# One stage of a perceiver kernel: weights and turned context laid out by the host, both precision parts of the context made by GpSimd, the bias sum in PSUM, two buffers for stored weights

### What does this kernel compute?

```python
# x (4,128,128), ctx (4,2048,128), dist (4,128,2048); L = 4 layers, 16 heads of 64, K = 32
for i in range(4):                                     # cross attention; src = ctx
    q = einsum('bfd,dnh->bfnh', norm(x), Wq[i]) * 64 ** -0.5
    k = einsum('btd,dnh->btnh', src, Wk[i])
    v = einsum('btd,dnh->btnh', src, Wv[i])
    qs_bias = (relu(dist[..., None] @ Wth[i] + bth[i]) @ Wto[i] + bto[i])[..., 0]
    logits = einsum('btnh,bfnh->bnft', k, q) + mask + qs_bias[:, None]
    x = x + einsum('bnft,btnh->bfnh', softmax(logits), v) @ Wo[i]
    x = x + relu(norm(x) @ Wf1[i] + bf1[i]) @ Wf2[i] + bf2[i]
# then x + norm(x), a causal self-attention block, and 8 experts with the best 2 weighted
```

### Which lines change?

The host lays the arrays out: all four head weights in one array per layer, already turned, so that the merges read them as they land; the context both natural and turned; the small weights of the bias network as one row; the bias of the hidden layer by columns. The kernel no longer turns weights, context or that bias on TensorE. GpSimd makes both 16-bit parts of the natural and of the turned context. The running sum of the first bias lies in four banks of PSUM, and the merges go round the other four. The relu units are written to the loop's own `unit` buffers. The merged weights of odd and even layers lie in different buffers, and the last pair (layer 0) is not stored. The side rows are loaded from ScalarE's queue. The diff, cut to its core:

```diff
-        raw = sbuf(tmp, "raw", [128, 2, 4 * NH * HD])
-        ctx_n = sbuf(tmp, "ctx_n", [128, NB, 128])
-        bias_sum = sbuf(tmp, "bias_sum", [128, T])
-        first_unit = sbuf(tmp, "first_unit", [128, 2, T])
-        w_t = sbuf(tmp, "w_t", [128, 3, NH // 2, 128])
-        bf1_rows = sbuf(tmp, "bf1_rows", [L * FC, 128])
-        ps = psum(tmp, "ps_pro", [128, 8, 512])
+        raw = sbuf(tmp, "raw", [128, 2, 4, PAIRS, 128])
+        ctx_in_rows = sbuf(tmp, "ctx_in_rows", [128, 2, T])
+        w_other = sbuf(tmp, "w_other", [128, 2, NH, 128])
+        ps = psum(tmp, "ps_pro", [128, RING, 512])
+        ps_bias = psum(tmp, "ps_bias", [128, T])
...
         fills = []
         for i in range(L):
-            fills += [("turn_w", i, w, c) for w in range(3) for c in range(2)]
-            fills += [("turn_c", i, 0, c) for c in range(4)]
             fills += [("merge", i, w, c) for w in range(2) for c in range(4)]
-        fills += [("turn_b", 0, 0, 0), ("turn_x", 0, 0, 0)] + [("query", 0, 0, c) for c in range(3)]
+            if i == 1:
+                fills += [("turn_x", 0, 0, 0)]
+        fills += [("query", 0, 0, c) for c in range(3)]
         where = {f: i for i, f in enumerate(fills)}
 
-        split = [f[0] in ("turn_c", "query") for f in fills]
-        by_vector = [split[i] or i % 5 == 1 for i in range(len(fills))]
+        split = [f[0] == "query" for f in fills]
+        by_vector = [split[i] or i % 4 == 1 for i in range(len(fills))]
 
         def emptied(eng, i):
 
             eng.wait_ge(emptied_v if by_vector[i] else emptied_a, by_vector[:i + 1].count(by_vector[i]))
+
+        def merged(i, w):
+
+            return (w_score, w_value)[w][:, :, :] if i % 2 else w_other[:, w, :, :]
+
+        def due(n, k):
+
+            return n * (K - 6) < (k - 4) * len(fills)
-                    sp.dma_start(dst[L - 1 - i], (w_score, w_value)[w][:, :, :]).then_inc(merged_out[w], 16)
-            gw = gw_all[:, :].rearrange("p (l n) -> p l n", l=L)
...
-                sp.dma_start(gw[:, :, n * K:(n + 1) * K], src.unsqueeze(0).to_broadcast([128, L, K])).then_inc(gw_in, 16)
-            for l in range(L):
-                sp.dma_start(gw[:, l, 3 * K:3 * K + 1], a["L0_xattn_bto"][l:l + 1, :].to_broadcast([128, 1])).then_inc(gw_in, 16)
-            sp.dma_start(side[:, 0:T], v["side_dram"][0]).then_inc(side_in[0], 16)
+                    sp.dma_start(dst[L - 1 - i], merged(i, w)).then_inc(merged_out[w][i % 2], 16)
+            def weights(i):
+
+                if i >= 2:
+                    sp.wait_ge(filled, where[("merge", i - 2, 1, 3)] + 1)
+                sp.dma_start(raw[:, i % 2, :, :, :].rearrange("p w c d -> p (w c d)"),
+                             a["head_weights"][L - 1 - i]).then_inc(raw_in[i % 2], 16)
+
+            def context(i, w):
+
+                if i:
+                    sp.wait_ge((lower_ctx, lower_turned_ctx)[w], i)
+                sp.dma_start(ctx_in_rows[:, w, :], v["ctx_dram"][B - 1 - i, w]).then_inc(ctx_in[w], 16)
+
+            def parts(i):
+
+                sp.wait_ge(lower_ctx, i + 1)
+                sp.dma_start(parts_dram[B - 1 - i], ctx_h[:, 1 - i % 2, :, :, :]).then_inc(parts_out[i % 2], 16)
+
+            sp.dma_start(gw_all[:, :], a["side_weights"].to_broadcast([128, L * 4 * K])).then_inc(gw_in, 16)
             sp.dma_start(x_all[:, :, :], v["x_dram"]).then_inc(x_in, 16)
+            sp.dma_start(bf1_t[:, :], a["bf1_columns"]).then_inc(bf1_in, 16)
             sp.dma_start(mask[:, :], v["mask_dram"][0:1, :].to_broadcast([128, T])).then_inc(mask_loaded, 16)
-            sp.dma_start(bf1_rows[:, :], a["L0_xattn_bf1"].rearrange("l (c p) -> (l c) p", p=128)).then_inc(bf1_in, 16)
-            for i in range(L):
-                lay = L - 1 - i
-                if i >= 2:
-                    store(i - 2)
-
-                    sp.wait_ge(filled, where[("merge", i - 2, 1, 3)] + 1)
-                for w in range(3):
-                    sp.dma_start(raw[:, i % 2, w * 1024:(w + 1) * 1024], weights[w][lay]).then_inc(raw_in[i % 2], 16)
-                sp.dma_start(raw[:, i % 2, 3072:4096].rearrange("p (c d) -> p c d", d=128), wo_dram[lay]).then_inc(raw_in[i % 2], 16)
-                if i >= 1:
-                    sp.wait_ge(filled, where[("turn_c", i - 1, 0, 3)] + 1)
-                    sp.wait_ge(lower_ctx, i)
-                    sp.dma_start(parts_dram[B - i], ctx_h[:, 0, :, :, :]).then_inc(parts_out, 16)
-                sp.dma_start(ctx_n[:, :, :], v["ctx_dram"][B - 1 - i]).then_inc(ctx_in, 16)
-                if i == 1:
-
-                    sp.wait_ge(mask_used, 1)
-                    sp.dma_start(mask[:, :], v["mask_dram"][1:2, :].to_broadcast([128, T])).then_inc(mask_loaded, 16)
-                    sp.dma_start(side[:, T:2 * T], v["side_dram"][1]).then_inc(side_in[1], 16)
-            for i in (2, 3):
-                store(i)
-            sp.wait_ge(lower_ctx, B)
-            sp.dma_start(parts_dram[0], ctx_h[:, 0, :, :, :]).then_inc(parts_out, 16)
-            sp.wait_ge(parts_out, 16 * B)
+            context(0, 0)
+            weights(0)
+            context(0, 1)
+            weights(1)
+            context(1, 0)
+            context(1, 1)
+            parts(0)
+            sp.wait_ge(mask_used, 1)
+            sp.dma_start(mask[:, :], v["mask_dram"][1:2, :].to_broadcast([128, T])).then_inc(mask_loaded, 16)
+            context(2, 0)
+            store(0)
+            weights(2)
+            context(2, 1)
+            parts(1)
+            sp.dma_start(side[:, T:2 * T], v["side_dram"][1]).then_inc(side_in[1], 16)
+            context(3, 0)
+            store(1)
+            weights(3)
+            context(3, 1)
+            parts(2)
+            parts(3)
+            store(2)
+            for i in range(2):
+                sp.wait_ge(parts_out[i], 32)
             sp.wait_ge(side_in[1], 16)
             for w in range(2):
-                sp.wait_ge(merged_out[w], 16 * L)
+                sp.wait_ge(merged_out[w][0], 32)
+                sp.wait_ge(merged_out[w][1], 16)
+            sp.wait_ge(bf1_in, 16)
...
-            def split_ctx(i):
-
-                pool.wait_ge(ctx_in, 16 * (i + 1))
-                if i >= 1:
-                    pool.wait_ge(parts_out, 16 * i)
-                pool.tensor_copy(ctx_h[:, 0, 0, :, :], ctx_n[:, :, :]).then_inc(upper_ctx, 1)
+            def split_natural(i):
+
+                par = 1 - i % 2
+                pool.wait_ge(ctx_in[0], 16 * (i + 1))
+                if i >= 2:
+                    pool.wait_ge(parts_out[i % 2], 16)
+                src = ctx_in_rows[:, 0, :].rearrange("p (k d) -> p k d", d=128)
+                pool.tensor_copy(ctx_h[:, par, 0, :, :], src).then_inc(upper_ctx, 1)
                 pool.wait_ge(upper_ctx, i + 1)
-                pool.tensor_tensor(ctx_h[:, 0, 1, :, :], ctx_n[:, :, :], ctx_h[:, 0, 0, :, :], ALU.subtract).then_inc(lower_ctx, 1)
+                pool.tensor_tensor(ctx_h[:, par, 1, :, :], src, ctx_h[:, par, 0, :, :], ALU.subtract).then_inc(lower_ctx, 1)
+
+            def split_turned(i):
+
+                lo = (B - 1 - i) * T
+                pool.wait_ge(ctx_in[1], 16 * (i + 1))
+                pool.tensor_copy(ctx_t[:, 0, lo:lo + T], ctx_in_rows[:, 1, :]).then_inc(upper_turned_ctx, 1)
+                pool.wait_ge(upper_turned_ctx, i + 1)
+                pool.tensor_tensor(ctx_t[:, 1, lo:lo + T], ctx_in_rows[:, 1, :], ctx_t[:, 0, lo:lo + T],
+                                   ALU.subtract).then_inc(lower_turned_ctx, 1)
 
             pool.wait_ge(rows, 1)
             pool.tensor_tensor(rdev[:, :], dev[:, :], half[:, 1:2].to_broadcast([128, B]), ALU.pow).then_inc(powed, 1)
             add_bto(0)
-            split_ctx(0)
+            split_natural(0)
             pool.wait_ge(rows, 2)
             pool.tensor_tensor(dev[:, 0:1], moments[:, 0, 1:2], half[:, 0:1], ALU.pow).then_inc(powed, 1)
-            split_ctx(1)
+            split_turned(0)
+            split_natural(1)
+            split_turned(1)
             add_bto(1)
-            for i in range(2, B):
-                split_ctx(i)
+            split_natural(2)
+            split_turned(2)
+            split_natural(3)
+            split_turned(3)
...
-                    emptied(pe, n - 8)
-                bank = ps[:, n % 8, :]
-                if what == "turn_w":
+                if n >= RING:
+                    emptied(pe, n - RING)
+                bank = ps[:, n % RING, :]
...
-                        for k in range(6):
-                            emptied(pe, where[("turn_w", i, k // 2, k % 2)])
+                        pe.wait_ge(raw_in[i % 2], 16 * (i // 2 + 1))
...
+                        mm = pe.matmul(bank[:, k * 128:(k + 1) * 128], raw[rows_, i % 2, 2 * w, pair, :],
+                                       raw[rows_, i % 2, 2 * w + 1, pair, :], start=True, stop=True)
...
+                    eng.wait_ge(merged_out[w][i % 2], 16)
...
```

(116 more changed lines are left out.)

### What did one profiled run look like?

One profiled execution on the slowest core, in us unless ns is written; L12 is line 12 of the kernel. 1 busy time (PEld: TensorE's weight loads), 2 busy tenths in 40 slices (PEclk: granted clock), 3 DMA queues, 4 the chain that ended last, 5 costly groups with the idle time before them and its releaser, 6 DMA issues. The chain is left out here.

```text
span 2172.6 us, 34414 instructions
## 1 busy us (share of the span) xinstructions
PE 1956.2 (90%) x12305; PEld 1292.6 (59%) x12305; DVE 1911.6 (88%) x2880; ACT 1779.9 (82%) x1752; POOL 1777.8 (82%) x1025
## 2 busy tenths in 40 slices
PE   3769989998999999998999999989998999997789
PEld 3745556565656566655656565656565666665577
DVE  6989999999999999999999999999998999742541
ACT  5778989898989899988989898989898999632343
POOL 3428989999999989998989899999999899996200
PEclk8578999999999999999999999999999999998789
DMA  6738999989999999989999998999999989896300
GB/s 206 272 110 157 168 187 170 182 167 184 184 186 188 176 184 168 186 166 174 170 201 171 190 174 180 169 181 184 188 188 169 183 149 171 158 159 111 88 1 6
DMA packets 1100893, 359.02 MB, mean 165 GB/s; under 512 B 1075310, under 2 KB 1087284, under 8 KB 1092404
## 3 DMA queue, kind: packets, MB, share of 16 engines
q1 hardware_dynamic: 1096316, 356.61, 83.2%
q10 hardware_dynamic: 4408, 0.22, 0.1%
HBM read 75.47 MB, written 12.85 MB: 41 GB/s over the span
## 5 line engine op out<-in xcount | busy, mean ns | idle before, releaser
L503 ACT ACTIVATE unit<-side,gw_all 128x2048 f32<-128x2048 f32 x480 | 1003.4, 2091 | 149.3 <-DVE ps_g L602 146.2
L293 POOL TENSOR_TENSOR part<-probs,part 128x1024 f16<-128x1024 f32 x512 | 1105.7, 2181 | 20.5 <-DMA probs_t<-part 1.3
L602 DVE SCALAR_TENSOR_TENSOR ps_g<-unit,gw_all,ps_g 128x1536 f32<-128x1536 f32 x450 | 937.0, 2082 | 0.0
L404 PE MATMUL ps_u<-probs_t,ctx_h 128*128 128x256 f16 x6144 | 758.4, 274 | 44.0 <-DMA probs_t<-part 43.0
L381 PE MATMUL ps_s<-ctx_t,q_t 128*128 128x512 f16 x2976 | 732.5, 382 | 65.3 <-DVE tops L640 62.4
L404 PEld LDWEIGHTS ps_u<-probs_t,ctx_h 128*128 128x128 f16 x6144 | 597.8, 98 | 235.8 <-issue 76.6
L640 DVE CUSTOM_DVE_ANT_0 probs<-ps_s,bias 128x1024 f32<-128x1024 f32 x496 | 605.4, 1220 | 34.9 <-issue 29.4
L284 POOL CAST part<-probs 128x2048 f16<-128x2048 f32 x256 | 484.4, 1892 | 98.5 <-ACT probs L558 91.9
L381 PEld LDWEIGHTS ps_s<-ctx_t,q_t 128*128 128x128 f16 x2976 | 273.1, 98 | 476.7 <-DVE tops L640 178.1
L558 ACT ACTIVATE probs<-probs,negmax 128x2048 f32<-128x2048 f32 x256 | 510.7, 1995 | 39.7 <-DVE negmax L673 39.6
L417 PE MATMUL ps_g<-unit,diag 128*128 128x512 f32 x450 | 233.3, 600 | 5.7 <-DVE ps_g L602 5.7
(11 more groups left out here) (199 smaller groups left out, 1373.3 us busy)
## 6 DMA issues: line engine op xcount, KB each, us to landing
side<-in_fside_BxSxS SPq DMA_DIRECT2D x16, 1024.0 KB, 7.2
mask<-in_mask_Bx1x1xS_ff SPq DMA_DIRECT2D x16, 1024.0 KB, 6.6
ctx_h<-ctx_parts SPq DMA_DIRECT2D x15, 1024.0 KB, 6.2
probs_t<-part SPq DMA_TRANSPOSE x512, 4.5
ctx_parts<-ctx_h SPq DMA_DIRECT2D x4, 1024.0 KB, 6.7
score_weights<-w_score SPq DMA_DIRECT2D x4, 1024.0 KB, 4.4
value_weights<-w_value SPq DMA_DIRECT2D x4, 1024.0 KB, 4.8
w<-in_L_ffn_w SPq DMA_DIRECT2D x16, 256.0 KB
```

What stands on the lines that cost most here:

```text
L293: pool.tensor_tensor(part[:, j % 2, 1, lo:hi], probs[:, j % 2, lo:hi], part[:, j % 2, 0, lo:hi], ALU.subtract).then_inc(done, 1)
L404: mm = pe.matmul(out, ctx_h[:, of % 2, c_part, k, :], probs_t[:, pair % 2, p_part, k, :, :].rearrange("p h f -> p (h f)"), start=k == 0 an ...
L503: act.activation(unit[:, m % 2, :], side[:, lo:lo + T], ACT.Relu, scale=gw(to, k), bias=gw(to, K + k)).then_inc(unit_ready, 1)
L602: dve.scalar_tensor_tensor(out=bias[:, 1 - par, :] if m == K - 1 else ps_g[:, 0:hi], in0=unit[:, m % 2, 0:hi], scalar=gw(s + 1, 2 * K + m) ...
```

### What were the times without the change?

| what | value |
|---|---|
| measured, median of 3 runs | 2178.43 us |
| profiled execution | 2174.42 us |
| its span | 2172.6 us |
| VectorE busy | 1911.6 us (88%) |
| GpSimd busy | 1777.8 us (82%) |
| preparation, last VectorE instruction | 137.8 to 140.2 us |
| first 170 us: merge evictions by VectorE | 7, 0.68 us each |
| first 170 us: evictions of turned weights by VectorE | 5, 3.4 us together |
| first 170 us: relu units of ScalarE in the preparation | 32, 67.1 us |
| first 170 us: GpSimd casts of the context, mask | 4, 9.3 us; 2, 6.4 us |
| a 1 MB load of side rows, issue to landing, whole run | 7.2 us (median) |
| the same, first 160 us | 10.1 us (median) |

### What happened to the run time?

Change in run time: -1.5%.

The changed kernel takes 2142.51 us, the median of four runs (2141.43 to 2146.61), against 2177.68 us (2172.81 to 2178.48) for the kernel before in the same comparison: a ratio of 0.9847, 95% interval 0.9826 to 0.9867. The time lies in the forecast range, 7.5 us under the forecast 2150.

A forecast was written before the change was run, and what follows sets the result against it. The prediction took VectorE's work to set the preparation, with the main loop untouched. Its terms, -8 -13 -9 +2 = -28 us from a measured 2178.4, gave 2150 us, with a range of 2140 to 2161.

The forecast's parts named there:

- What bounds the stage: In the preparation: VectorE, busy almost without a gap from 20.0 us, sets the stage; ScalarE, TensorE and GpSimd have slack.
- The other half: After the preparation: the main loop is untouched, so what the preparation saves should reach the end of the span.
- The start: Start of the preparation: side rows loaded first let VectorE begin near 12 us in place of 20.0, -8 us.
- The evictions: VectorE in the preparation: 16 context subtractions and five of turned weights go, one merge eviction comes, -13 us.
- The interference: VectorE's 30 additions in the preparation: GpSimd's hold falls from 18.8 us to about 10 with the sum in PSUM, -9 us.
- Stalls: In the preparation: waits on late weights behind the smaller ring take back 2 us.
- The way named to a slower kernel: Preparation: GpSimd's doubled splits hold VectorE as now, another 19 us; merges wait another 12; about 2188 us; slower chance 0.03.

### Why was the prediction right, and where it was not?

**The main cause.** The kernel is faster because its preparation ends at 108.0 us in place of 140.5, and that takes two parts of the change together. With everything changed but the running sum of the bias left in SBUF, the preparation ended at 140.3 us and the kernel took 2177.0 us, against 2168.9 us for the kernel before beside it: no gain. With the sum alone moved to PSUM in the kernel before, it ended at 142.7 us and took 2172.7 us: no gain either. The sum in PSUM frees VectorE's additions from GpSimd's subtractions (70.5 us for 30, where they took 102.1 with the sum in SBUF beside the same GpSimd instructions). The other part lets VectorE use what is freed: with the sum in PSUM and the context still turned by TensorE, but the weights laid out by the host, the preparation ended at 113.9 us in place of 142.7. That it is the layout of the weights, and not the smaller changes that came with it, is likely and not shown.

**What bounds the stage: right.** The forecast said that VectorE's work ends the preparation and the other engines have slack. Nineteen further evictions of 0.69 us, 13.1 us in all, moved the end by 8.4 us; with them a normalisation of VectorE happened to miss GpSimd's subtraction, which gave 3.8 us back, and 1.8 us came out of VectorE's idle time. The slack of the others is not large, though: in the kernel before, with the sum alone in PSUM and four banks, VectorE stood idle 22 us before its additions. The other half, that the saving reaches the end of the span, holds in the main: 32.4 us in the preparation, 35.2 us between the medians. How exactly is open. In a later comparison the changed kernel with the old order of its first loads ended its preparation 34.7 us earlier than the kernel before and took only 26.1 us less, and the loop's own time differed by up to 9 us between profiled executions (2027.9 to 2036.7 us).

**The start, forecast at -8 us: right in size, less so in its reason.** VectorE's first product came 9.2 us earlier. The forecast gave the queue of its own and the one small load as the reason. With seven small loads and the side rows behind them on SyncE's queue, it still came at 13.4 us; only 2.6 of the 9.2 us are theirs. The rest came with what else was changed, probably the other arrays laid out by the host; it was not isolated. Nor did the 2.6 us reach the end of the preparation, which came 2.2 us earlier in that kernel: there `x_n`, the normalised rows of the first step, was not held up (0.41 us for 4.22), and VectorE stood idle 1.0 us less.

**The evictions, forecast at -13 us: right.** The 16 of the turned context (10.2 us) and five of turned weights (3.4) went, and merge evictions rose from 4.7 to 5.5 us: -12.8. Giving the turned context back to TensorE, with its 16 evictions, moved the end by 5.9 us only, since `x_n` then took 3.7 us less: it no longer met a subtraction of GpSimd.

**The interference, forecast at -9 us: the step that failed.** It said that an addition with its sum in PSUM still pays 0.16 us for each us of GpSimd's work, since the loop's addition "rises from 1.81 to 2.08 us". It does not rise. The 2082 ns is the mean of two shapes that the page of the profile counts as one group. The same group of the kernel before, with shapes kept apart (line, engine, operation, shapes, count; busy us, mean ns; idle before):
```profile
L602 DVE SCALAR_TENSOR_TENSOR ps_g<-unit,gw_all,ps_g 128x2048 f32<-128x2048 f32 x225 | 528.9, 2351 | 0.0
L602 DVE SCALAR_TENSOR_TENSOR ps_g<-unit,gw_all,ps_g 128x1536 f32<-128x1536 f32 x225 | 408.0, 1814 | 0.0
```
Both shapes run at their undisturbed times under a GpSimd that is 82% busy. The right price of the interference was zero, and the additions gave 18.8 us, not 9. The same view held the opposite case, overlooked: with the mask, which lies in SBUF, in place of the sum, the addition averages 2952 ns over 15 steps against 2351.
```profile
L602 DVE SCALAR_TENSOR_TENSOR ps_g<-unit,gw_all,mask 128x2048 f32<-128x2048 f32 x15 | 44.3, 2952 | 0.0
```

**What the sum lacked.** Two costs on the other side: the normalised rows, which read and write SBUF, now meet GpSimd's subtractions and take 7.5 us more (one of the five operations 3.97 us and one 4.22 us, where each took 0.35), and the first product, written to PSUM, takes 2.35 us for 1.28. The Trainium skill ("VectorE: DVE Perf Modes", "Why PSUM operands drop a tier") says that an operand in PSUM takes such an operation out of its faster mode; 2354 ns against 1285 agrees. With these the sum is -9.2 -12.8 -18.8 +7.5 +1.1 = -32.2 us; measured, -32.4. So it is in part luck that the forecast of -28 us came near: it had the interference 9.8 us too dear, and left out 8.6 us of costs.

**Stalls, forecast at +2 us: about zero, but a smaller ring can cost far more.** The idle time before the additions went from 4.2 to 3.7 us. The forecast blamed late weights and the smaller ring and priced them together. In the kernel before, four banks in place of eight moved the end of the preparation from 140.5 to 152.1 us; with the weights and the context no longer turned through it, no such wait shows (3.7 us of idle time before the additions, 4.0 us where the context alone was turned through it again).

**Terms that are not additive.** The forecast added terms as if each could be had alone. Moving the sum freed 18.8 us of VectorE in the kernel before too, and it came back as idle time (22.4 us before the additions in place of 4.2, ScalarE waiting for TensorE's banks). The way named to a slower kernel, that GpSimd's doubled splits hold VectorE as before, was close to what happens with the sum in SBUF (140.3 us at the end of the preparation), and was averted by the place of the sum alone.

### What carries over to other kernels?

Where VectorE and GpSimd work side by side on large SBUF tiles, keep one input of VectorE's long two-input operations in PSUM: it costs nothing per addition (2.35 us in either place) and frees both engines. The price here was 1.1 us once, for the first product, and four banks; taken from TensorE's ring in the kernel before, four banks cost 11.6 us. Before a price is taken from a group's mean, split the group by shape; a mean between two undisturbed times (1.81 and 2.35 us) looks just like contention, and a mean of 1.25 us can be three operations of 0.34 us and one that was held for 3.97. An engine that is busy all the time hides the next limit, so a term taken off it counts only as far as that limit, and it is worth asking which part of a change moves it.

### What did the hardware show that was not expected?

The interference is no small surcharge on every operation, and both sides pay. Beside GpSimd's subtractions, additions with both inputs in SBUF took up to 5.99 us for 2.35, and GpSimd's subtractions 6.0 us for 4.1; with the sum in PSUM, 30 additions lay between 2.336 and 2.357 us. A very small operation can lose most: 128x128 elements, 0.35 us of work, took 4.22 us. In four kernels that differed little it ended about 0.08 us after the GpSimd instruction that it met, each time. So what it took hung on how much of that one was left: all of a subtraction (4.22 us), or the last 0.3 to 0.4 us of a cast or of an operation on the mask (0.41, 0.42 and 0.49 us). That is 3.8 us on the path of a stage.

TensorE's granted clock between 50 and 80 us was 0.56 of full speed in the kernel before and 1.00 after the change, with TensorE busy 23.8 and 19.9 of those 30 us, and 0.56 again with the context turned by TensorE (24.4 us busy). A value of 0.56 is a mixture of its two levels, 1.2 and 2.4 GHz; 1.00 is the upper one. The end of the preparation did not follow it: with the context turned by TensorE it came 5.9 us later, and VectorE's 10.4 us of evictions less the 3.7 us that `x_n` gave back account for that. Why the clock stayed high after the change was not tried.
